# Row order of the experts' results, and the size of their loads, in a mixture-of-experts kernel on one core

### Which function is being tuned?

```python
shared = gelu(x @ W1s + b1s) @ W2s + b2s
rw = jax.nn.softmax(x @ Wr, axis=-1)
topw, topi = jax.lax.top_k(rw, K)                       # K = 2 of 8 experts
topw = topw / jnp.sum(topw, axis=-1, keepdims=True)
...
h = gelu(jnp.einsum('bsd,edf->bsef', x, W1p) + b1p)     # only the chosen two are computed by the kernel
priv = jnp.einsum('bsef,efd->bsed', h, W2p) + b2p
routed = jnp.einsum('bsed,bse->bsd', priv, mask)
return shared + routed                                  # and the residual x is added
```

### What does the change do?

A result's row number was `k*8192 + t*128 + p` (choice k, tile t, partition p); it becomes `p*128 + t*2 + k`. A partition's results for eight tiles and both choices are then 16 rows of 512 bytes in one run, and one load of 1 MB takes the place of two of 512 KB. The buffer has the same layout per partition as the run, so the two adds read every other row of 128 numbers. Rows that pad an expert's last tile go where they went.

```diff
-    results_v = results_dram[0:TOP * TOKENS, :].rearrange("(k t p) d -> p k t d", p=P, k=TOP)
+    results_v = results_dram[0:TOP * TOKENS, :].rearrange("(p t k) d -> p t k d", p=P, k=TOP)
...
-        yb = w_f[:, 0:2 * TOP * CT * D].rearrange("p (c k t d) -> p c k t d", c=2, k=TOP, t=CT)
+        yb = w_f[:, 0:2 * TOP * CT * D].rearrange("p (c t k d) -> p c t k d", c=2, k=TOP, t=CT)
...
-                    hold(sp, s_yb[c], 32 * k)
-                for j in range(TOP):
-                    sp.dma_start(yb[:, c, j, :, :], results_v[:, j, bass.ds(CT * m, CT), :]).then_inc(s_yb[c], 16)
+                    hold(sp, s_yb[c], 16 * k)
+                sp.dma_start(yb[:, c, :, :, :], results_v[:, bass.ds(CT * m, CT), :, :]).then_inc(s_yb[c], 16)
...
-                V.tensor_scalar(ids, ids, float(2 * GROUP), None, ALU.add)
+                V.tensor_scalar(ids, ids, float(2 * TPG * TOP), None, ALU.add)
...
-                dve.wait_ge(s_yb[c], 32 * (k + 1))
+                dve.wait_ge(s_yb[c], 16 * (k + 1))
...
-                V.tensor_tensor(a, a, yb[:, c, 0, :, :], ALU.add).then_inc(s_add0, 1)
+                V.tensor_tensor(a, a, yb[:, c, :, 0, :], ALU.add).then_inc(s_add0, 1)
                 dve.wait_ge(s_add0, m + 1)
-                V.tensor_tensor(a, a, yb[:, c, 1, :, :], ALU.add).then_inc(s_add, 1)
+                V.tensor_tensor(a, a, yb[:, c, :, 1, :], ALU.add).then_inc(s_add, 1)
...
-    places[:, K_PLACE:K_PLACE + 2 * TPG * TOP] = p[:, None] + (t * P + k * TOKENS).reshape(1, -1)
+    places[:, K_PLACE:K_PLACE + 2 * TPG * TOP] = p[:, None] * TILES * TOP + (t * TOP + k).reshape(1, -1)
```

### What does the profiler show before the change?

The page is one execution under the profiler, slowest core; times in us unless marked ns, Lnnn a source line. Parts: engine busy times, 40 slices in busy tenths (PEclk is TensorE's granted clock), DMA queues, the critical chain, the costliest instruction groups (busy, mean ns, idle before and its releaser), DMA issues.

```text
span 619.1 us, 17774 instructions
## 1 busy us (share of the span) xinstructions
PE 486.8 (79%) x4413; PEld 365.8 (59%) x4414; DVE 462.7 (75%) x1649; ACT 447.3 (72%) x960; POOL 322.8 (52%) x336
## 2 busy tenths in 40 slices
PE   1476666677665663599879999999999999997993
PEld 0354444555454542267657777777777777784773
DVE  6378888888878875496557777777777777774896
ACT  2375566665556664568579899999999999997881
POOL 4023677777776777683005555555555555555000
PEclk9779677777777775699999999999999999999998
DMA  6511222222222511102113232323222322221998
GB/s 174 162 27 37 76 62 65 68 64 68 69 83 82 149 45 47 36 31 69 35 36 86 69 85 68 85 68 85 68 83 71 84 70 81 73 64 50 273 296 235
DMA packets 76013, 53.92 MB, mean 87 GB/s; under 512 B 15554, under 2 KB 69067, under 8 KB 75988
## 3 DMA queue, kind: packets, MB, share of 16 engines
q1 hardware_dynamic: 67012, 34.57, 21.8%
q0 software_dynamic: 8976, 19.04, 8.8%
HBM read 29.30 MB, written 24.28 MB: 87 GB/s over the span
## 4 chain that ended last, share of the span: by engine, by line
PE 43%; POOL 21%; issue 14%; DVE 9%; DMA 6%; ACT 4%; SPq 2%; DVEq 0%; POOLq 0%; ACTq 0%
POOL expert_rows L457 16%; PE bank L1239 6%; PE bank L1217 5%; PE bank L1241 5%; PE bank L1240 5%; PE bank L1219 5%; PE bank L1218 5%; PE bank L1228 5%; POOL rstd L469 4%; PE bank L1207 3%; DMA w_f<-w 3%; DMA w_f<-expert_results 2%; DVE is_rel L938 1%; DVE acc L1039 1%; POOL var_eps L467 1%
## 5 line engine op out<-in xcount | busy, mean ns | idle before, releaser
L497 POOL DMA_INDIRECT expert_results<-xn,yid x144 | 142.0, 986 | 142.0 <-DVE xn L1026 119.1
L457 POOL DMA_INDIRECT expert_rows<-rowbuf,pos x128 | 134.9, 1054 | 59.7 <-issue 36.2
L619 ACT ACTIVATE axT<-bank,bias_t 128x256 f32<-128x256 f32 x288 | 119.4, 465 | 18.8 <-PE bank L1219 12.8
L1076 PE MATMUL bank<-axT,xnT 128*64 128x128 f32 (+1 forms) x768 | 61.8, 318 | 25.4 <-ACT axT L533 25.4
L1217 PE MATMUL bank<-xth,w_h 128*128 128x256 f16 x288 | 78.6, 273 | 1.2 <-DVE xtl L1015 0.9
L1219 PE MATMUL bank<-xth,w_l 128*128 128x256 f16 x288 | 78.5, 273 | 0.0
L1218 PE MATMUL bank<-xtl,w_h 128*128 128x256 f16 x288 | 78.5, 273 | 0.0
L519 ACT ACTIVATE rowbuf<-acc,shift,rstd 128x256 f32 (+1 forms) x64 | 33.2, 590 | 56.9 <-DVE shift L798 37.3
L1001 DVE SCALAR_TENSOR_TENSOR is_rel<-axT,is_rel 128x512 f16<-128x512 f32 x72 | 50.0, 694 | 32.2 <-ACT is_rel L627 32.2
L1076 PEld LDWEIGHTS bank<-axT,xnT 128*64 128x64 f32 x768 | 49.3, 172 | 39.0 <-issue 19.5
L1001 DVE SCALAR_TENSOR_TENSOR hid_parts<-axT,hid_parts 128x512 f16<-128x512 f32 x72 | 49.9, 692 | 27.1 <-ACT hid_parts L627 27.1
(11 more groups left out here) (180 smaller groups left out, 1385.7 us busy)
## 6 DMA issues: line engine op xcount, KB each, us to landing
xt<-expert_rows SPq DMA_DIRECT2D x72, 130.0 KB, 2.3
w_f<-expert_results SPq DMA_DIRECT2D x16, 512.0 KB, 5.5
acc<-x SPq DMA_DIRECT2D x16, 256.0 KB, 3.0
out<-acc SPq DMA_DIRECT2D x8, 512.0 KB, 3.9
w_f<-w SPq DMA_DIRECT2D x1, 2304.0 KB, 16.4
expert_results<-xn,yid POOLq DMA_INDIRECT x144
adj_sb<-adj SPq DMA_DIRECT2D x16, 128.0 KB, 2.3
expert_rows<-rowbuf,pos POOLq DMA_INDIRECT x128, 2.3
```

The source lines that it names most:

```text
L457: nc.gpsimd.indirect_dma_start(out=rows_dram[:, :], out_offset=bass.IndirectOffsetOnAxis(ap=pos[:, c, t, j:j + 1], axis=0), in_=rowbuf[:, ...
L497: nc.gpsimd.indirect_dma_start(out=results_dram[:, :], out_offset=bass.IndirectOffsetOnAxis(ap=yid[:, c, h:h + 1], axis=0), in_=yt[:, c, h ...
L619: last = nc.scalar.activation(hid[:, f, RB * c:RB * (c + 1)], bank[:, 2 * c + f // 2, RB * (f % 2):RB * (f % 2 + 1)], ACT.Gelu, bias=bias_ ...
L1076: MM(out_ps, xnT[:, c, n * NODES:(n + 1) * NODES], axT[:, rels[0]:rels[-1] + 1, n * NODES:(n + 1) * NODES], start=(n < 2), stop=False, ski ...
```

### How fast was the old version?

| | |
|---|---|
| time, median of 3 | 621.33 us (620.63 to 621.48) |
| profiled execution, span | 619.1 us (its time is within the three above) |
| PE, DVE, ACT, POOL busy | 486.8, 462.7, 447.3, 322.8 us |
| scatters of results | x144, 64 KB each, from 323 to 568 us |
| loads of results | x16, 512 KB each, 5.5 us from issue to landing |
| stores of the output | x8, 512 KB each, 3.9 us from issue to landing |
| memory traffic over the span | 53.92 MB, mean 87 GB/s |

### Did it help?

About level: a run takes 0.18% less time than it did.

Over 20 executions of each kernel the median went from 621.52 us to 620.57 us. The ratio is 0.9982, with a 95% interval of 0.9976 to 0.9989: 1.1 us less, between 0.7 and 1.5. The forecast was 619.9 us, 1.4 us less than before. The gain of 0.18% lies just under the 0.2% by which the prediction parted its chances, and its interval of 0.11 to 0.24% holds both sides.

The account below looks back on a forecast made before the run. The prediction took VectorE to set the third stage's pace, with load waits of 0.77 and 1.36 us at its ends. Gains at both ends less 0.1 us for scatters made about 1.4 us off 621.3: 619.9 us, between 618.8 and 621.5.

Parts of the forecast that it names:

- VectorE sets the pace of the third stage: Third stage, 576.4 to 610.7 us: VectorE's timeline has no gap worth naming, so faster loads can give only 2.1 us.
- a load between the two ends: Third stage, loads between the first and the last step: claimed to be hidden already, so nothing to gain there.
- The first load's earlier landing returns 0.3 to 0.7 us: Start of third stage: VectorE waits 0.77 us before the first add; an earlier landing returns 0.3 to 0.7 us.
- The last load returns 1.0 to 1.36 us: Last step's add, after a 1.36 us wait: the load lands 1 us earlier or more, returning 1.0 to 1.36 us.
- the store: End of third stage: the last transfer of results, 6.08 us on the chain, shares the engines with a store.
- The scatters cost 0.1 us more: Drain of the result writes: rows at distances of 64 KB, last landing of 3.12 us not hidden; 0.1 us charged.
- the adds keep their 1.22 us: VectorE's adds of results: unchanged at 1.22 us, since both layouts give them runs of 128 numbers.
- The issue of the second half starts late: SyncE's queue, 1.76 us on each of the last two issues: one load ends the second half's almost 1 us delay.

### Why the prediction held in its direction and missed a step

**The cause of the outcome.** The kernel became 0.18% faster (1.1 us, between 0.7 and 1.5) because the load of the last step's results lands earlier: VectorE's wait for it fell from 1.36 to 0.58 us, and from the start of the third stage to the end of the trace it is 51.3 us instead of 52.1. The load, issued now as one of 1 MB in pieces of 8 KB, took 6.03 us from its issue to its landing instead of 6.65, and was issued 0.16 us earlier in the stage. The traces place 0.78 of the 1.1 us; the rest lies within the interval and no run places it. With that one load put back to small pieces, and the other seven left fast, the wait was 1.40 us, the stretch 52.1 us again, and the ratio to the kernel before 0.9996 (0.9987 to 1.0005). With all loads in small pieces and only the row order new, it was 1.44 us, 52.2 us and 1.0007 (0.9998 to 1.0016). With the last load fetched early into a third buffer, the old and the new layout ended alike, at ratios of 0.9973 and 0.9971.

**"VectorE sets the pace of the third stage": wrong.** This is the step that failed. It was read from a timeline without gaps between 576.4 and 610.7 us. But from the first VectorE instruction of the stage to the last sum of the shared expert it took 43.89 or 43.90 us in both kernels and in six variants of them, whether the first load was waited for by 0.77 us or not at all. That last sum waits for TensorE. The tables of windows, kernel before and then after, show TensorE without a pause for 20 us (length, then PE, PEld, DVE, ACT and POOL busy, granted clock, DMA share, GB/s):

```profile
580.00:600.00 20.00, 20.00 (x225) 14.43 (x224) 19.73 (x19) 17.23 (x24) 0.00 (x0) 1.00 1.05 288
```

```profile
580.00:600.00 20.00, 20.00 (x216) 14.03 (x214) 19.47 (x19) 16.78 (x23) 0.00 (x0) 1.00 0.92 290
```

VectorE is nearly as busy, so a busy share or a timeline doesn't settle which of the two leads. The rows of ScalarE, which stands between TensorE and VectorE, do. In the kernel before, 580 to 592 us, with the idle time in brackets:

```profile
580.13 1.26 ACT L593 ACTIVATE axT<-bank,b_f 128x512 f32<-128x512 f32 x2 [1.10 <-DVE hid_parts L938]
...
585.37 1.26 ACT L593 ACTIVATE axT<-bank,b_f 128x512 f32<-128x512 f32 x2 [0.59 <-DVE is_rel L938]
```

In the kernel after, in the same stretch:

```profile
580.48 1.33 ACT L592 ACTIVATE axT<-bank,b_f 128x512 f32<-128x512 f32 x2 [0.76 <-PE bank L1139]
...
585.97 1.33 ACT L592 ACTIVATE axT<-bank,b_f 128x512 f32<-128x512 f32 x2 [0.76 <-PE bank L1139]
```

Before, VectorE was late from its first wait and ScalarE waited for it; it was catching up. One step is one pair of adds, two instructions of L938 (which form the lower part of the hidden values for TensorE) and one sum. These are rows of it in the kernel before and then in the kernel after, each with the last sum but one:

```profile
592.40 1.21 DVE L1039 TENSOR_TENSOR acc<-acc,w_f 128x1024 f32 x1
...
594.79 2.35 DVE L938 SCALAR_TENSOR_TENSOR is_rel<-axT,is_rel 128x1024 f16<-128x1024 f32 x2
...
597.66 1.22 DVE L1039 TENSOR_TENSOR acc<-acc,w_f 128x1024 f32 x1
...
607.63 0.68 DVE L946 SCALAR_TENSOR_TENSOR acc<-bank,acc 128x512 f32 x1
```

```profile
592.47 1.22 DVE L1038 TENSOR_TENSOR acc<-acc,w_f 128x1024 f32 x1
...
594.86 2.58 DVE L937 SCALAR_TENSOR_TENSOR is_rel<-axT,is_rel 128x1024 f16<-128x1024 f32 x2
...
597.96 1.22 DVE L1038 TENSOR_TENSOR acc<-acc,w_f 128x1024 f32 x1
...
608.33 0.68 DVE L945 SCALAR_TENSOR_TENSOR acc<-bank,acc 128x512 f32 x1
```

A step is 5.26 us where VectorE catches up and 5.49 us where it keeps to TensorE's pace; the difference lies in the pair of L938, which has 0.23 us to spare. Before, the first add stood 576.38 - 574.92 = 1.46 us behind the start of the sum ahead of it, instead of 0.60 us after, so VectorE started 0.86 us late. It made this up at up to 0.23 us a step, and by the last sum but one the two kernels stood alike: 607.63 - 566.99 = 40.64 us before, 608.33 - 567.68 = 40.65 us after. In the third step it gained nothing, since there it waited again. These are the rows of the kernel before:

```profile
586.31 0.68 DVE L946 SCALAR_TENSOR_TENSOR acc<-bank,acc 128x512 f32 x1
587.12 1.23 DVE L1039 TENSOR_TENSOR acc<-acc,w_f 128x1024 f32 x1
```

The add stands 587.12 - 586.31 = 0.81 us behind the start of its sum and not 0.60 us: the second half of that step's load was issued at 581.5 us and took 5.4 us. So a load between the two ends was not quite hidden, against what the prediction had said, and it cost nothing either. A gapless timeline can be that of an engine paying off a delay, and a wait may cost nothing although no gap follows it.

**"The first load's earlier landing returns 0.3 to 0.7 us": it returned nothing,** for that reason. The wait itself did go, from 0.77 us to none. What remained of VectorE's delay near the end, 0.16 to 0.18 us, set the issue of the last load that much later before the change; but in the run with the row order alone this load was issued as early as in the kernel after, and the wait for it was 1.44 us, so the earlier issue alone brought nothing that shows.

**"The last load returns 1.0 to 1.36 us": right in kind, too large.** It returned 0.78 us. The load was to land at least 1 us earlier; it took 6.03 us from issue to landing instead of 6.65. Ahead of it in the same queue stands a store of 512 KB that the change leaves in pieces of 512 bytes, issued 0.68 us earlier. The tables of windows, kernel before and then after, with the same columns, show the rate of the two together from 607 to 611 us, and then the last microsecond of it:

```profile
607.00:611.00 4.00, 3.07 (x49) 2.78 (x49) 3.79 (x5) 0.00 (x0) 0.00 (x0) 1.00 1.05 296
...
610.00:611.00 1.00, 0.84 (x16) 0.67 (x12) 0.83 (x2) 0.00 (x0) 0.00 (x0) 1.00 1.03 291
```

```profile
607.00:611.00 4.00, 2.76 (x47) 2.47 (x45) 3.83 (x5) 0.15 (x1) 0.00 (x0) 1.00 1.01 301
...
610.00:611.00 1.00, 1.00 (x22) 1.00 (x20) 0.97 (x2) 0.00 (x0) 0.00 (x0) 1.00 1.03 385
```

At the start of the stage, where loads run alone, the rates are 306 and 422 GB/s. Together with the store they are nearly equal over the 4 us, and the faster load shows only at their end, with 385 against 291 GB/s. The prediction named the store but took nothing off for it. That the store ahead is the reason for the shortfall fits these rates and wasn't tried by a run.

**"The scatters cost 0.1 us more": no cost shown.** From the last scatter to the first load it is 3.19 us before and 3.18 us after, and with the row order changed alone the kernel's ratio was 1.0007 (0.9998 to 1.0016). That the adds keep their 1.22 us was right, though not quite for the reason given: in the kernel before each add read a single run of 1024 numbers, and now it reads eight runs of 128.

**"The issue of the second half starts late": a small part.** In the last step of the kernel before, the second half was issued 606.83 - 606.26 = 0.57 us behind the first and not almost 1 us. With two loads of 512 KB in pieces of 4 KB, whose second half was issued 606.06 - 605.52 = 0.54 us behind the first, the two issues still took 1.54 us, but the wait fell to 0.79 us. Most of the gain came with the pieces, not with the number of issues.

The sum was 1.4 us, and that the measured 1.1 us is so near it is in part luck. The terms, with their own bounds, add up to 1.2 to 2.0 us; one of them, 0.3 to 0.7 us at the start, was empty, and the trace shows 0.78 us at the end where 1.0 to 1.36 us were put.

### What carries over to other kernels?

An engine without gaps isn't yet the one that sets the pace: measure a stretch between two fixed instructions, and see whether its steps grow once the engine stops waiting at its start. In this kernel a faster load paid only for the transfer that nothing can hide, here the last one, and that one can as well be issued earlier into free space: the third buffer in the old layout shortened the stretch from the stage's start to the end by 1.3 us, where the new layout shortened it by 0.8 us (the ratios, 0.9973 and 0.9982, point the same way, but their intervals overlap). When a load is made faster, look at what stands ahead of it in its queue.

### What did the runs show of the hardware?

Pieces of 8 KB were read at 422 GB/s and pieces of 512 bytes at 306 GB/s, in windows of 4 us in which only these loads ran; pieces of 4 KB gave 393 GB/s. The tables of windows of the kernel before, the row order alone, two loads in pieces of 4 KB, and the kernel after, with the columns named above:

```profile
573.00:577.00 4.00, 4.00 (x38) 2.47 (x36) 2.45 (x3) 3.35 (x5) 0.00 (x0) 1.00 1.16 306
```

```profile
573.00:577.00 4.00, 4.00 (x38) 2.47 (x36) 2.54 (x4) 3.33 (x5) 0.00 (x0) 1.00 1.16 305
```

```profile
572.00:576.00 4.00, 4.00 (x38) 2.47 (x36) 2.98 (x4) 3.32 (x5) 0.00 (x0) 1.00 1.00 393
```

```profile
573.00:577.00 4.00, 4.00 (x38) 2.46 (x36) 2.98 (x4) 3.32 (x5) 0.00 (x0) 1.00 1.00 422
```

The window of the 4 KB run begins 2.2 us behind the issue of its first load and that of the kernel after 1.9 us, so the start of the transfers doesn't explain the lower 393. Whether the size of the pieces does or the doubled number of loads wasn't told apart, and each figure is from one trace. The second row tells that a distance of 64 KB didn't matter here: the same small pieces, now that far apart from one partition to the next, came at 305 GB/s.

The Trainium skill, in "Perfetto Trace Analysis", section "DMA Optimizations", says that transfers under 2 KB carry a marked overhead each, and that batching them into pieces of 4 or 8 KB raises the rate. The four rows agree. The Trainium skill, in "DMA: Bandwidth & Descriptors", section "Latency and other measured facts", tells of rates that fall where rows are 512 KB or more apart by powers of two; no run here has such a distance, and at 64 KB none of it showed.
